# Three element-wise steps to GpSimd, and gamma by broadcast DMA instead of matmuls

## The chip, the cores and the metric

The kernel runs on one Trainium2 chip, on all 8 of its cores. Each core computes one batch element of 2048 rows by 1024 features and shares nothing with the others. The metric is the device time of the slowest core in microseconds (us).

## What is computed

A macaron layer: half a feed-forward step, a retention block, half a feed-forward step, each behind a layer norm and with a residual sum. The feed-forward quantizes its input and its weight in blocks of 32 to a grid of six-bit values.

```python
def _L0_ffn_ref(x, weight, bias):
    xq, xs = _mx_quantize(x2)      # blocks of 32: scale = max|block| / 7.5, nearest grid value
    wq, ws = _mx_quantize(w2)
    xd = (xq * xs[..., None]).reshape(x2.shape)
    wd = (wq * ws[..., None]).reshape(w2.shape)
    return xd @ wd.T + bias

def _retention(X, Wq, Wk, Wv):     # 8 heads of 128
    gammas = 1.0 - jnp.exp2(-5.0 - jnp.arange(H))
    scores = einsum('bhnd,bhmd->bhnm', q, k) / sqrt(DH)
    decay = where(diff >= 0, exp(log(gammas) * diff), 0.0)
    ret = einsum('bhnm,bhmd->bhnd', scores * decay, v)
    return group_norm(ret)

x = x + 0.5 * ffn(layernorm(x))
h = layernorm(x)
x = x + (silu(h @ W_G) * retention(h)) @ W_O
x = x + 0.5 * ffn(layernorm(x))
```

The decay gamma^(n-m) is split: row n of q is multiplied by gamma^n / sqrt(DH), row m of k by gamma^-m, and the causal mask does the rest.

## The kernel before, in words

Everything lives in one SBUF tensor of bytes, `arena`, of which the program cuts views; so nearly every row of the profile reads `arena<-arena`. The PSUM tiles are `psc` (four slots of 128x512 f32), `pbig` (128x1024 f32) and `pt0`, `pt1` (transposes). One Python function, `emit`, is run once per engine and emits that engine's share; the order on every engine is the order in which `emit` is written, and semaphores are counted (`v` for VectorE, `s` for ScalarE, `t` for TensorE, `wa` to `wd` for loads). All operations pass through one helper, so all have line L60; groups are told apart by operation, tile and shape.

The stages, one after the other:

- **Weight quantization** (`ffn_sublayer(build_wdt=True)`, first loop): the feed-forward weight in 8 blocks of 128 rows. Beside it ScalarE sums the layer-norm statistics of x.
- **First feed-forward loop**: 16 rows (a row is 128 rows of x by 1024 features), each quantized, transposed and multiplied by the weight.
- Layer norm, transposes of the normed x into `tt_sb`, x spilled to DRAM.
- **Projections**: `load_weight` casts a weight to bf16, `project_featmajor` makes q and k with features on the partitions, `project_rowmajor` makes v and the gate.
- Heads (scores, retention, group norm), output projection, and the **last feed-forward loop** with its stores.

A row `rc` of a feed-forward loop, as VectorE runs it: `q_stageA(rc)` (block maxima, scales, scaled x), then step B2 of the row before (`q_B2`, lines 300 to 325: rounding correction in four operations, then three tensor_tensors that add the correction, multiply by the grid step and multiply by the block scale into bf16), then `ffn_evac(rc-2)` (PSUM plus residual, lines 456 to 464), then step B1 of this row (`q_B1`, lines 275 to 293: six operations that find the grid step from the square). ScalarE's order in the same row is: square (`q_yy`), cast to integer (`q_cast`, after B1), the next row's centred x (`x_d`), the eight copies of the transposes of row `rc-1` out of `pt`. TensorE transposes row `rc-1` and multiplies it: 16 matmuls of 128x512 and 4 for the bias, into half of `psc`. The weight loop has the same steps without the eviction; ScalarE has two layer-norm chunks between cast and copies there. Buffers of consecutive rows alternate; B1 and B2 share the scratch `rb_buf` / `cm_buf`.

`project_featmajor` works through 8 heads. For a head it needs gamma on all 128 partitions (`gam_sb`, two buffers). `rows_dma` loads one row of 2048 as two bf16 halves (`hi` and `lo`); `build_gamma` spreads them over the partitions with matmuls against a row of ones into `pbig`, and ScalarE copies `pbig` to `gam_sb`, half a row at a time. Then 4 pieces of 8 matmuls each go to the four slots of `psc`, and VectorE multiplies each piece by gamma into q or k. Gamma of head `hc+2` is built after the pieces of head `hc`:

```python
                gam_done.append(c.cnt["v"])
                if hc + 2 < H:
                    build_gamma(hc + 2)
                    if hc + 4 < H:
                        rows_dma(hc + 4)
```

Of the kernel before, what the change touches and what calls it, by code (L numbers as in the profile page):

```python
# [16 lines left out]
S = 2048  # L17
# [14 lines left out]
SEMS = ("ld", "g", "v", "s", "t", "wa", "wb", "wc", "wd", "ga", "gb")  # L32
# [51 lines left out]
def build_program(stop_after="full"):  # L84
# [6 lines left out]
    qsch_dr = nc.dram_tensor("qsch", [H, S], BF16, kind="ExternalInput").ap()  # L91
    qscl_dr = nc.dram_tensor("qscl", [H, S], BF16, kind="ExternalInput").ap()
    ksch_dr = nc.dram_tensor("ksch", [H, S], BF16, kind="ExternalInput").ap()
    kscl_dr = nc.dram_tensor("kscl", [H, S], BF16, kind="ExternalInput").ap()
# [52 lines left out]
    hrow_sb = [vbf(O_G + 16384, S), vbf(O_G + 20480, S)]  # L147
    lrow_sb = [vbf(O_G + 24576, S), vbf(O_G + 28672, S)]
# [45 lines left out]
    def emit(c: Ctx):  # L194
# [80 lines left out]
        def q_B1(p, yy_s):  # L275
            c.wait("vector", "s", yy_s)
            c.op("vector", "tensor_scalar", qb2, qb1, 4.0, 0.125,
                 ALU.is_ge, ALU.mult).inc("v")
            c.op("vector", "tensor_scalar", rb_buf, qb1, 16.0, 0.25,
                 ALU.is_ge, ALU.mult).inc("v")  # L280
            c.wait("vector", "v")
            c.op("vector", "scalar_tensor_tensor", qb2, qb2, 0.125, rb_buf,
                 ALU.add, ALU.add).inc("v")
            c.wait("vector", "v")
            c.op("vector", "tensor_scalar", rb_buf, rb_buf, 24.0, 12.0,
                 ALU.mult, ALU.add).inc("v")
            c.wait("vector", "v")
            c.op("vector", "scalar_tensor_tensor", rb_buf, qb2, -32.0, rb_buf,
                 ALU.mult, ALU.add).inc("v")
            c.wait("vector", "v")  # L290
            c.op("vector", "tensor_tensor", qby_y[p], qby_y[p], rb_buf,
                 ALU.mult).inc("v")
            return c.cnt["v"]
# [45 lines left out]
        def ffn_sublayer(build_wdt, emit_out=False):  # L339
# [5 lines left out]
            global qby_y, rb_buf, cm_buf  # L345
            if build_wdt:
                qby_y = [qby, qb3]
                rb_buf = qb0
                cm_buf = qb0
# [14 lines left out]
                def w_B2(k):  # L364
                    xg = wtr[k - 2] if k >= 2 else 0
                    wxd[k] = q_B2(k % 2, wcast[k], ffntmp, wdrow_sb[k % 2], xg)

                def w_tr(k):
                    c.wait("tensor", "v", wxd[k])
# [7 lines left out]
                for jc in range(KC):  # L377
# [3 lines left out]
                    c.wait("vector", wsem, dma_here[jc])  # L381
                    wy[jc] = q_stageA(jc % 2, wst_sb[jc % 2], None)
# [3 lines left out]
                    wtq[jc] = q_B1(jc % 2, wyy[jc])  # L386
# [20 lines left out]
            rb_buf = wst_sb[0]  # L407
            cm_buf = wst_sb[0]
            sd = {}; xy = {}; xyy = {}; xtq = {}; xcast = {}; xxd = {}
            tr_done = {}  # L410
# [3 lines left out]
            def x_d(rc, guard_v):  # L414
                c.wait("scalar", "v", guard_v)
                c.op("scalar", "activation", db[rc % 2], x_sb[:, rc, :],
# [3 lines left out]
            def x_B2(k):  # L420
                xg = tr_done[k - 2] if k >= 2 else 0
                xxd[k] = q_B2(k % 2, xcast[k], db[(k + 1) % 2],
                              xdrow_sb[k % 2], xg)

            def x_tr(k):
                c.wait("tensor", "v", xxd[k])
# [47 lines left out]
            for rc in range(RC):  # L474
                if _PARANOID:
                    c.fence()
                c.wait("vector", "s", sd[rc])
                xy[rc] = q_stageA(rc % 2, db[rc % 2], ln_rstd[:, rc:rc + 1])
# [5 lines left out]
                xtq[rc] = q_B1(rc % 2, xyy[rc])  # L484
# [87 lines left out]
        pbig_sq = [0]  # L572

        def project_featmajor(dst, hi_dr, lo_dr):
            piece = []
            gam_done = []
            row_t = {}
            ld_h = {}
            ld_l = {}
            gam_sh = {}  # L580

            def rows_dma(h):
                sh = "wa" if h % 2 == 0 else "wb"
                sl = "wc" if h % 2 == 0 else "wd"
                if h >= 2:
                    c.wait("sync", "t", row_t[h - 2])
                c.wait("sync", sh)
                c.op("sync", "dma_start", out=hrow_sb[h % 2][0:1, :],
                     in_=hi_dr[h:h + 1, :]).inc(sh, 16)
                ld_h[h] = c.cnt[sh]  # L590
                c.wait("sync", sl)
# [382 lines left out]
```

How the kernel before makes its waits and increments, by code:

```python
    def inc(self, sem, n=1):  # L42
        self.ctx.cnt[sem] += n
        if self.inst is not None:
            self.inst.then_inc(self.ctx.sems[sem], n)
        return self
# [16 lines left out]
    def wait(self, eng, sem, val=None):  # L63
        v = self.cnt[sem] if val is None else val
        if v <= 0:
            return
        if self.cur == eng:
            getattr(self.nc, eng).wait_ge(self.sems[sem], v)
```

## Time and profile before

| what | value |
|---|---|
| median of the timed runs | 1974.85 us (2 runs, 1973.31 to 1976.39) |
| profiled execution | 1902.95 us |
| its span on the slowest core | 1901.4 us |
| spans of the 8 cores | 1882.6 to 1901.4 us |
| VectorE (DVE) busy | 990.7 us, 52% |
| TensorE (PE) busy | 895.3 us, 47% |
| ScalarE (ACT) busy | 573.3 us, 30% |
| GpSimd (POOL) busy | 29.7 us, 2% |
| chain that ended last | PE 43%, DVE 24%, ACT 13%, issue 11%, DMA 6% |

The span runs from the first to the last instruction of the core; what is left of the execution's time lies around it. Busy shares are means over stages that have different limits, so a stage is read by its own stretch. GpSimd does no arithmetic in this kernel: it issues DMAs.

### The profile page before, as it was taken

To read this page: it belongs to the slowest core of one execution; us is meant where nothing else is said; L and a number is where in the kernel's file an instruction comes from. 1 tells how busy PE (TensorE), PEld (TensorE's weight loads), DVE (VectorE), ACT (ScalarE), POOL (GpSimd) and SP (SyncE) were. 2 spreads that over 40 slices of the span, in tenths; PEclk is the share of its full clock that TensorE was granted. 3 is DMA by queue.
4 is the path that set the end of the run, shared out by engine and by line. 5 is a ranking of instruction groups with operands and counts; after the bars stand their busy time and mean duration, and the time that the engine had idled before them with its cause. 6 is when DMAs were issued, how large, how long until landed. Compare 5 with 4: busy or idle time off the path is not lost.

```text
span 1901.4 us, 15736 instructions; the slowest of 8 cores (1882.6 to 1901.4 us)
## 1 busy us (share of the span) xinstructions
PE 895.3 (47%) x4032; PEld 372.6 (20%) x4032; DVE 990.7 (52%) x1289; ACT 573.3 (30%) x1446; POOL 29.7 (2%) x53
## 2 busy tenths in 40 slices
PE   0011254444606384885966555554444703445345
PEld 0000011111102131232423332332222301111111
DVE  2997888888602122112001444544452228888884
ACT  0444222222186110110323444344440262222220
POOL 0000000000001000000000000000000100000000
PEclk9999966666555597677988777767676955666666
DMA  6101000000004202003020000000004400000000
GB/s 222 33 22 42 3 1 0 1 0 1 0 7 171 89 1 89 1 1 111 1 67 1 1 1 1 1 1 1 1 1 155 155 0 11 34 22 23 33 23 33
DMA packets 16804, 64.64 MB, mean 34 GB/s; under 512 B 1968, under 2 KB 1968, under 8 KB 16464
## 3 DMA queue, kind: packets, MB, share of 16 engines
q1 hardware_dynamic: 9664, 36.38, 6.0%
q0 software_dynamic: 7056, 27.27, 3.9%
q8 instruction: 38, 0.62, 0.1%
q14 instruction: 46, 0.38, 0.1%
HBM read 44.76 MB, written 18.87 MB: 33 GB/s over the span
## 4 chain that ended last, share of the span: by engine, by line
PE 43%; DVE 24%; ACT 13%; issue 11%; DMA 6%; SPq 1%; DVEq 1%; ACTq 0%; POOL 0%; POOLq 0%
PE psc L60 33%; DVE arena L60 24%; ACT arena L60 13%; PE pbig L60 6%; PE pt L60 4%; DMA arena<-wo 1%; DMA arena<-wf 1%; DMA arena<-wk 1%; DMA arena<-wq 1%; DMA arena<-wv 1%; SPq L60 1%; DMA arena<-wg 1%; DVEq L68 1%; ACTq L68 0%; ACT L60 0%
## 5 line engine op out<-in xcount | busy, mean ns | idle before, releaser
L60 PE MATMUL psc<-arena 128*128 128x512 bf16 (+1 forms) x2240 | 668.5, 452 | 85.4 <-DVE arena L60 66.3
L60 PE MATMUL pt<-arena 128*128 128x128 bf16 x576 | 136.6, 263 | 834.2 <-ACT arena L60 598.4
L60 PEld LDWEIGHTS psc<-arena 128*128 128x128 bf16 (+1 forms) x2240 | 230.1, 109 | 453.4 <-issue 309.2
L60 DVE TENSOR_SCALAR arena<-arena 128x1024 f32<-128x1024 f32 (+4 forms) x348 | 169.2, 506 | 206.7 <-ACT arena L60 153.8
L60 DVE TENSOR_TENSOR arena<-arena 128x1024 f32<-128x1024 f32 (+2 forms) x220 | 249.5, 1134 | 24.3 <-DVE arena L60 1.8
L60 DVE SCALAR_TENSOR_TENSOR arena<-arena 128x1024 f32<-128x1024 f32 (+3 forms) x211 | 240.4, 1139 | 30.0 <-ACT arena L60 7.8
L60 PEld LDWEIGHTS pt<-arena 128*128 128x128 bf16 x576 | 60.0, 104 | 921.3 <-issue 910.3
L60 DVE TENSOR_TENSOR arena<-psc,arena 128x128 bf16<-128x128 f32 (+1 forms) x192 | 81.5, 425 | 284.1 <-PE psc L60 283.0
L60 ACT ACTIVATE arena<-arena 128x1024 f32<-128x1024 f32 (+2 forms) x187 | 184.4, 987 | 144.3 <-DVE arena L60 135.0
L60 ACT CAST arena<-arena 128x1024 int32<-128x1024 f32 x40 | 41.8, 1046 | 502.0 <-DVE arena L60 502.0
L60 ACT COPY arena<-pt 128x128 bf16<-128x128 bf16 x576 | 138.4, 266 | 179.0 <-PE pt L60 174.9
L60 PE MATMUL pbig<-arena 128*128 128x128 bf16 (+1 forms) x1216 | 142.1, 254 | 77.3 <-DMA arena<-kscl 25.8
L60 ACT CAST arena<-psc 128x512 bf16<-128x512 f32 (+1 forms) x224 | 106.3, 497 | 142.8 <-PE psc L60 102.5
L60 PEld LDWEIGHTS pbig<-arena 128*128 128x128 bf16 (+1 forms) x1216 | 89.0, 103 | 144.4 <-issue 117.4
L60 DVE CAST arena<-arena 128x1024 bf16<-128x1024 f32 x42 | 29.1, 694 | 150.0 <-PE psc L60 57.8
L60 ACT COPY arena<-pbig 128x1024 f32<-128x1024 f32 x32 | 32.4, 1013 | 204.1 <-PE pbig L60 204.1
L60 DVE CAST arena<-psc 128x512 bf16<-128x512 f32 x96 | 66.3, 691 | 48.7 <-PE psc L60 46.7
L60 DVE SCALAR_TENSOR_TENSOR arena<-psc,arena 128x1024 f32<-128x1024 f32 x32 | 39.2, 1225 | 64.6 <-PE psc L60 54.2
L60 DVE TENSOR_REDUCE arena<-arena 128x32 f32<-128x1024 f32 x40 | 48.5, 1212 | 29.8 <-DMA arena<-wf 27.1
L60 ACT ACTIVATE arena<-pbig 128x128 f32<-128x128 f32 x128 | 35.6, 278 | 44.7 <-DVE arena L60 33.9
L60 DVE TENSOR_TENSOR arena<-arena,psc 128x1024 f32<-128x1024 f32 x16 | 19.5, 1221 | 40.0 <-PE psc L60 37.7
L60 ACT ACTIVATE arena<-psc 128x512 bf16<-128x512 f32 x32 | 19.0, 598 | 33.8 <-PE psc L60 33.8
(15 smaller groups left out, 134.3 us busy)
## 6 DMA issues: line engine op xcount, KB each, us to landing
arena<-x SPq DMA_DIRECT2D x4, 2048.0 KB, 21.1
xspill<-arena POOLq DMA_DIRECT2D x16, 512.0 KB, 3.0
arena<-xspill POOLq DMA_DIRECT2D x16, 512.0 KB, 3.9
out<-arena POOLq DMA_DIRECT2D x16, 512.0 KB, 3.1
arena<-wf SPq DMA_DIRECT2D x8, 512.0 KB
arena<-wq SPq DMA_DIRECT2D x8, 512.0 KB
arena<-wk SPq DMA_DIRECT2D x8, 512.0 KB
arena<-wv SPq DMA_DIRECT2D x8, 512.0 KB
```

The lines of the kernel that those rows point to most:

```text
L60: inst = getattr(getattr(self.nc, eng), name)(*a, **k)
L68: getattr(self.nc, eng).wait_ge(self.sems[sem], v)
```

## The change

It has two parts.

In the feed-forward, step B2 is cut in two. `q_B2a` keeps the first four operations on VectorE. `q_gq` runs the last three tensor_tensors on GpSimd, counted by a new semaphore `gq`; the transposes and the buffers' next writers wait for `gq` where they waited for `v`. Operands are moved so that the two engines don't share scratch: the grid step lies in two buffers (`s_par`), and B1 works in place on the square (`qb1`). With that, one pair of tensor_scalars in B1 and one in B2a, which stood without a wait in between, get one.

In the projections `build_gamma`, `rows_dma` and the split into halves go. Gamma comes as one f32 row of 2048 by a DMA that reads the row 128 times, one copy for each partition, into the same two buffers. It is issued by SyncE, for head `hc` once VectorE has finished head `hc-2`, and it is the multiply on VectorE that waits for it, not TensorE.

```diff
-        def q_B1(p, yy_s):
+        def q_B1(p, yy_s, k, q_g):
+            sbuf = s_par[k % 2]
             c.wait("vector", "s", yy_s)
-            c.op("vector", "tensor_scalar", qb2, qb1, 4.0, 0.125,
-                 ALU.is_ge, ALU.mult).inc("v")
-            c.op("vector", "tensor_scalar", rb_buf, qb1, 16.0, 0.25,
+            c.wait("vector", "gq", q_g)
+            c.op("vector", "tensor_scalar", sbuf, qb1, 4.0, 0.125,
                  ALU.is_ge, ALU.mult).inc("v")
             c.wait("vector", "v")
+            c.op("vector", "tensor_scalar", qb1, qb1, 16.0, 0.25,
+                 ALU.is_ge, ALU.mult).inc("v")
...
-        def q_B2(p, cast_s, scratch, out_bf, xd_guard_t):
+        def q_B2a(p, cast_s, scratch, sc_guard_g):
             c.wait("vector", "s", cast_s)
             c.wait("vector", "v")
-            if xd_guard_t:
-                c.wait("vector", "t", xd_guard_t)
+            c.wait("vector", "gq", sc_guard_g)
             c.op("vector", "scalar_tensor_tensor", scratch, qbi, -1.0,
                  qby_y[p], ALU.mult, ALU.add).inc("v")
             c.wait("vector", "v")
             c.op("vector", "tensor_scalar", qby_y[p], scratch, 0.5, None,
                  ALU.is_gt).inc("v")
-            c.op("vector", "tensor_scalar", cm_buf, scratch, -0.5, -1.0,
+            c.wait("vector", "v")
+            c.op("vector", "tensor_scalar", scratch, scratch, -0.5, -1.0,
                  ALU.is_le, ALU.mult).inc("v")
             c.wait("vector", "v")
-            c.op("vector", "scalar_tensor_tensor", scratch, qbi, 0.0,
+            c.op("vector", "scalar_tensor_tensor", qby_y[p], qbi, 0.0,
                  qby_y[p], ALU.bypass, ALU.add).inc("v")
-            c.wait("vector", "v")
-            c.op("vector", "tensor_tensor", scratch, scratch, cm_buf,
-                 ALU.add).inc("v")
-            c.wait("vector", "v")
-            c.op("vector", "tensor_tensor", scratch, scratch, qb2,
-                 ALU.mult).inc("v")
-            c.wait("vector", "v")
+            return c.cnt["v"]
+
+        def q_gq(p, k, na_v, scratch, out_bf, tr_guard_t):
+            c.wait("gpsimd", "v", na_v)
+            c.op("gpsimd", "tensor_tensor", qby_y[p], qby_y[p], scratch,
+                 ALU.add).inc("gq")
+            c.wait("gpsimd", "gq")
+            c.op("gpsimd", "tensor_tensor", scratch, qby_y[p], s_par[k % 2],
+                 ALU.mult).inc("gq")
+            c.wait("gpsimd", "gq")
+            if tr_guard_t:
+                c.wait("gpsimd", "t", tr_guard_t)
             sclb = q_scl2[p].unsqueeze(2).broadcast_to([128, 32, 32])
-            c.op("vector", "tensor_tensor", b32(out_bf), b32(scratch), sclb,
-                 ALU.mult).inc("v")
-            return c.cnt["v"]
+            c.op("gpsimd", "tensor_tensor", b32(out_bf), b32(scratch), sclb,
+                 ALU.mult).inc("gq")
+            return c.cnt["gq"]
...
             def x_tr(k):
-                c.wait("tensor", "v", xxd[k])
+                c.wait("tensor", "gq", xxd[k])
...
                 if rc + 2 < RC:
-                    x_d(rc + 2, xxd[rc - 1] if rc >= 1 else xy[rc])
+                    x_d(rc + 2, xna[rc - 1] if rc >= 1 else xy[rc],
+                        xxd[rc - 1] if rc >= 1 else 0)
...
-        def project_featmajor(dst, hi_dr, lo_dr):
+        def project_featmajor(dst, sc_dr):
...
             for hc in range(H):
-                shalf = gam_sh[hc]
+                gsem = "wa" if hc % 2 == 0 else "wb"
+                if hc >= 2:
+                    c.wait("sync", "v", gam_done[hc - 2])
+                c.wait("sync", gsem)
+                c.op("sync", "dma_start", out=gam_sb[hc % 2],
+                     in_=sc_dr[hc:hc + 1, :].partition_broadcast(128)).inc(gsem, 16)
+                ld_here = c.cnt[gsem]
...
                     c.wait("vector", "t")
-                    c.wait("vector", "s", shalf[nb // 2])
+                    c.wait("vector", gsem, ld_here)
...
-                if hc + 2 < H:
-                    build_gamma(hc + 2)
-                    if hc + 4 < H:
-                        rows_dma(hc + 4)
```

How instructions move, at three places. First VectorE in one settled row of a feed-forward loop, before: block maxima (TENSOR_REDUCE), scales, then B2 from the second of the two operations in the fourth line to the three tensor_tensors, the eviction (`psc,arena`), and the beginning of B1.

```order
L60 TENSOR_REDUCE arena<-arena 128x32
L60 TENSOR_SCALAR arena<-arena 128x32 x2
L60 RECIPROCAL arena<-arena 128x32
L60 SCALAR_TENSOR_TENSOR arena<-arena 128x1024 x2
L60 TENSOR_SCALAR arena<-arena 128x1024 x2
L60 SCALAR_TENSOR_TENSOR arena<-arena 128x1024
L60 TENSOR_TENSOR arena<-arena 128x1024 x3
L60 SCALAR_TENSOR_TENSOR arena<-psc,arena 128x1024
L60 TENSOR_SCALAR arena<-arena 128x1024 x2
```

The same row on VectorE after the change:

```order
L60 TENSOR_REDUCE arena<-arena 128x32
L60 TENSOR_SCALAR arena<-arena 128x32 x2
L60 RECIPROCAL arena<-arena 128x32
L60 SCALAR_TENSOR_TENSOR arena<-arena 128x1024 x2
L60 TENSOR_SCALAR arena<-arena 128x1024 x2
L60 SCALAR_TENSOR_TENSOR arena<-arena 128x1024
L60 SCALAR_TENSOR_TENSOR arena<-psc,arena 128x1024
L60 TENSOR_SCALAR arena<-arena 128x1024 x2
```

The three tensor_tensors between B2 and the eviction are gone; the eviction follows B2 directly. On GpSimd, which had only DMA issues, the first weight blocks now read as follows, with what each waits for: `v` is VectorE's semaphore, `gq` GpSimd's own, `t` TensorE's.

```order
L60 TENSOR_TENSOR arena<-arena 128x1024 [waits v]
L60 TENSOR_TENSOR arena<-arena 128x1024 [waits gq] x2
L60 TENSOR_TENSOR arena<-arena 128x1024 [waits v]
L60 TENSOR_TENSOR arena<-arena 128x1024 [waits gq] x2
L60 TENSOR_TENSOR arena<-arena 128x1024 [waits v]
L60 TENSOR_TENSOR arena<-arena 128x1024 [waits gq]
L60 TENSOR_TENSOR arena<-arena 128x1024 [waits gq,t]
```

The three operations of a block run one after the other, the first after VectorE's part of B2. Last, TensorE from the end of the first feed-forward loop into the Q projection, before: `pt` are transposes, `pbig` the matmuls that spread gamma, `psc` with x32 one head of a projection.

```order
L60 MATMUL psc<-arena 128x512 x20
L60 MATMUL pt<-arena 128x128 x128
L60 MATMUL pbig<-arena 128x512 x16
L60 MATMUL psc<-arena 128x512 x32
L60 MATMUL pbig<-arena 128x512 x8
L60 MATMUL psc<-arena 128x512 x32
L60 MATMUL pbig<-arena 128x512 x8
L60 MATMUL psc<-arena 128x512 x32
```

And after the change, up to the heads:

```order
L60 MATMUL psc<-arena 128x512 x20
L60 MATMUL pt<-arena 128x128 x8
L60 MATMUL psc<-arena 128x512 x20
L60 MATMUL pt<-arena 128x128 x128
L60 MATMUL psc<-arena 128x512 x1030
L60 MATMUL pbig<-arena 128x128 x8
```

The matmuls of all four projections follow one another on TensorE with nothing of another kind between them.

## Rows read from the trace of the kernel before

**Rows 1.** Busy time of each engine by stage, granted TensorE clock, DMA share.
```profile
core 7: us, PE busy (x) PEld busy (x) DVE busy (x) ACT busy (x) POOL busy (x), PEclk, DMA share, GB/s
36.00:182.00 146.00, 14.58 (x64) 6.68 (x64) 126.55 (x137) 68.28 (x145) 0.00 (x0) 1.00 0.07 22
182.00:525.00 343.00, 150.70 (x448) 47.23 (x448) 279.91 (x311) 77.75 (x178) 0.67 (x1) 0.67 0.02 6
...
640.00:735.40 95.40, 80.23 (x320) 30.81 (x320) 22.14 (x32) 16.21 (x16) 0.00 (x0) 0.88 0.01 1
...
757.70:870.50 112.80, 97.80 (x320) 34.90 (x320) 22.14 (x32) 16.20 (x16) 0.00 (x0) 0.74 0.00 1
...
892.00:949.50 57.50, 57.23 (x256) 25.39 (x256) 0.00 (x0) 18.26 (x32) 0.00 (x0) 0.97 0.06 19
...
1554.00:1901.40 347.40, 150.08 (x448) 47.19 (x448) 278.74 (x304) 75.84 (x175) 11.71 (x16) 0.62 0.06 25
```
**Rows 2.** Timeline, VectorE, two x rows: start, us, operation, [idle before <-releaser].
```profile
331.04 1.28 DVE L60 TENSOR_SCALAR arena<-arena 128x1024 f32<-128x1024 f32 x2
...
335.89 1.23 DVE L60 TENSOR_TENSOR arena<-arena 128x1024 f32<-128x1024 f32 x1
...
344.98 3.88 DVE L60 TENSOR_TENSOR arena<-arena 128x1024 f32<-128x1024 f32 x3
349.32 1.23 DVE L60 SCALAR_TENSOR_TENSOR arena<-psc,arena 128x1024 f32<-128x1024 f32 x1 [0.46 <-PE psc L60]
350.46 1.28 DVE L60 TENSOR_SCALAR arena<-arena 128x1024 f32<-128x1024 f32 x2
...
370.86 1.23 DVE L60 SCALAR_TENSOR_TENSOR arena<-psc,arena 128x1024 f32<-128x1024 f32 x1 [2.58 <-PE psc L60]
```
**Rows 3.** The same stretch of the timeline, ScalarE's cast and TensorE's matmuls.
```profile
321.09 8.64 PE L60 MATMUL psc<-arena 128*128 128x512 bf16 x20 [0.61 <-ACT arena L60]
...
337.20 1.05 ACT L60 CAST arena<-arena 128x1024 int32<-128x1024 f32 x1 [15.41 <-DVE arena L60]
...
342.62 6.53 PE L60 MATMUL psc<-arena 128*128 128x512 bf16 x20 [0.61 <-ACT arena L60]
```
**Rows 4.** Timeline, one row of the weight loop, VectorE and ScalarE.
```profile
80.75 1.23 DVE L60 TENSOR_TENSOR arena<-arena 128x1024 f32<-128x1024 f32 x1
...
89.41 3.88 DVE L60 TENSOR_TENSOR arena<-arena 128x1024 f32<-128x1024 f32 x3
...
91.05 1.06 ACT L60 ACTIVATE arena<-arena 128x1024 f32<-128x1024 f32 x1
93.21 1.29 DVE L60 TENSOR_SCALAR arena<-arena 128x1024 f32<-128x1024 f32 x2
```
**Rows 5.** Timeline, Q projection, TensorE around the gamma matmuls.
```profile
642.56 1.86 PE L60 MATMUL pbig<-arena 1*128 1x512 bf16 x4 [25.41 <-DMA arena<-qscl]
...
662.26 1.03 PE L60 MATMUL pbig<-arena 1*128 1x512 bf16 x4
...
665.54 7.08 PE L60 MATMUL psc<-arena 128*128 128x512 bf16 x32
```
**Rows 6.** Timeline, start of the program: broadcast load of the bias and its first reader.
```profile
1.06 0.38 SPq L60 DMA_DIRECT2D arena<-bias  x1
...
5.18 0.69 DVE L60 CAST arena<-arena 128x1024 bf16<-128x1024 f32 x1 [3.87 <-DMA arena<-bias]
```
**Rows 7.** Groups of instructions by form: busy us, mean ns, idle before.
```profile
L60 ACT ACTIVATE arena<-arena 128x1024 f32<-128x1024 f32 x168 | 180.4, 1075 | 110.5 <-DVE arena L60 101.2 <-ACT arena L60 0.7
L60 DVE TENSOR_TENSOR arena<-arena 128x1024 f32<-128x1024 f32 x145 | 177.7, 1225 | 16.2 <-DVE arena L60 1.4
```
**Rows 8.** Timeline, last feed-forward loop: GpSimd's store issues beside VectorE and alone.
```profile
1596.35 1.28 DVE L60 TENSOR_SCALAR arena<-arena 128x1024 f32<-128x1024 f32 x2
1597.04 0.72 POOL L60 DMA_DIRECT2D out<-arena  x1 [93.04 <-DVE arena L60]
...
1884.60 0.53 POOL L60 DMA_DIRECT2D out<-arena  x1 [19.87 <-DVE arena L60]
```

More of the change, by code:

```diff
@@ L31 @@
 ENGS = ("sync", "vector", "scalar", "tensor", "gpsimd")
[L32 removed]
+SEMS = ("ld", "g", "v", "s", "t", "gq", "wa", "wb", "ga", "gb")
 class _I:
@@ L364, in w_B2 @@
                 def w_B2(k):
-                    xg = wtr[k - 2] if k >= 2 else 0
-                    wxd[k] = q_B2(k % 2, wcast[k], ffntmp, wdrow_sb[k % 2], xg)
+                    na = q_B2a(k % 2, wcast[k], ffntmp,
+                               wxd[k - 1] if k >= 1 else 0)
+                    wxd[k] = q_gq(k % 2, k, na, ffntmp, wdrow_sb[k % 2],
+                                  wtr[k - 2] if k >= 2 else 0)
                 def w_tr(k):
-                    c.wait("tensor", "v", wxd[k])
+                    c.wait("tensor", "gq", wxd[k])
                     transpose_1024(wdrow_sb[k % 2],
@@ L381, in ffn_sublayer @@
                     c.wait("vector", wsem, dma_here[jc])
+                    c.wait("vector", "gq", wxd[jc - 2] if jc >= 2 else 0)
                     wy[jc] = q_stageA(jc % 2, wst_sb[jc % 2], None)
@@ L385, in ffn_sublayer @@
                         w_B2(jc - 1)
-                    wtq[jc] = q_B1(jc % 2, wyy[jc])
+                    wtq[jc] = q_B1(jc % 2, wyy[jc], jc,
+                                   wxd[jc - 2] if jc >= 2 else 0)
                     wcast[jc] = q_cast(jc % 2, wtq[jc])
@@ L412, in ffn_sublayer, with x_d @@
             mm_done = {}
-            def x_d(rc, guard_v):
+            def x_d(rc, guard_v, guard_g=0):
                 c.wait("scalar", "v", guard_v)
+                if guard_g:
+                    c.wait("scalar", "gq", guard_g)
                 c.op("scalar", "activation", db[rc % 2], x_sb[:, rc, :],
@@ L477, in ffn_sublayer @@
                 c.wait("vector", "s", sd[rc])
+                c.wait("vector", "gq", xxd[rc - 2] if rc >= 2 else 0)
                 xy[rc] = q_stageA(rc % 2, db[rc % 2], ln_rstd[:, rc:rc + 1])
@@ L570, in load_weight @@
             c.wait("tensor", "v")
-        pbig_sq = [0]
-        def project_featmajor(dst, hi_dr, lo_dr):
+        def project_featmajor(dst, sc_dr):
             piece = []
             gam_done = []
[L577 to L591, printed above, removed]
-                c.op("sync", "dma_start", out=lrow_sb[h % 2][0:1, :],
-                     in_=lo_dr[h:h + 1, :]).inc(sl, 16)
-                ld_l[h] = c.cnt[sl]
-            def build_gamma(h):
-                c.wait("tensor", "wa" if h % 2 == 0 else "wb", ld_h[h])
-                c.wait("tensor", "wc" if h % 2 == 0 else "wd", ld_l[h])
-                shalf = []
-                for half in range(2):
-                    c.wait("tensor", "s", pbig_sq[0])
-                    for cc in range(2):
-                        cols = half * 1024 + cc * 512
-                        c.op("tensor", "matmul",
-                             pbig[:, cc * 512:cc * 512 + 512], ones_row,
-                             hrow_sb[h % 2][0:1, cols:cols + 512],
-                             start=True, stop=False, skip_group_check=True)
-                        ins = c.op("tensor", "matmul",
-                                   pbig[:, cc * 512:cc * 512 + 512], ones_row,
-                                   lrow_sb[h % 2][0:1, cols:cols + 512],
-                                   start=False, stop=True,
-                                   skip_group_check=True)
-                        ins.inc("t")
-                    c.wait("scalar", "t")
-                    if h >= 2 and half == 0:
-                        c.wait("scalar", "v", gam_done[h - 2])
-                    c.op("scalar", "copy",
-                         gam_sb[h % 2][:, half * 1024:half * 1024 + 1024],
-                         pbig[:]).inc("s")
-                    pbig_sq[0] = c.cnt["s"]
-                    shalf.append(c.cnt["s"])
-                gam_sh[h] = shalf
-                row_t[h] = c.cnt["t"]
@@ L966 @@
     for b in range(8):
-        m = dict(x=X[b], bias=bias, qsch=qsch, qscl=qscl, ksch=ksch,
-                 kscl=kscl, m128=m128, ident=ident)
+        m = dict(x=X[b], bias=bias, qsc=qsc, ksc=ksc, m128=m128, ident=ident)
         m.update(ws)
```

61 lines of the change are left out of this document (24 added, 37 removed).

## The prediction

> **What bounds the kernel now.** I read the table of stages first, then one row of the feed-forward loop on VectorE, then what ScalarE and TensorE do in the same row, then the weight loop, then the gaps in the projections. The profiled execution took 1902.95 us (span 1901.4), 72 us under the median of the timed runs, 1974.85. I form differences inside the profile and subtract them unscaled from 1974.85, since no row says which stages the timed runs spend the 72 us in.
>
> The stages [rows 1]: weight quantization 36 to 182 us, first feed-forward loop 182 to 525, Q projection 640 to 735.4 (95.4 us), K projection 757.7 to 870.5 (112.8 us), V projection 892 to 949.5 (57.5 us), last feed-forward loop 1554 to 1901.4. Q, K and V each push 256 matmuls of 128x512 through TensorE; Q and K have 64 small ones more. V does it at a granted clock of 0.97 of the upper level (2.4 GHz), Q has 0.88, K 0.74.
>
> In the two x loops VectorE looks full (280 of 343 us busy), but it isn't what closes the loop. After its three tensor_tensors of a row it waits for TensorE before the PSUM eviction: 0.46 us in one row, 2.58 us in the next [rows 2]. The closed path is: step B1 ends at 337.12 (335.89 + 1.23) [rows 2], ScalarE casts at 337.20, the matmuls of the row before start at 342.62 after eight transposes and last 6.53 us [rows 3], the eviction follows at 349.32, B1 at 350.46 [rows 2]. Every other row the matmuls take 8.64 us instead [rows 3]. So the row is 19.4 or 21.5 us, 40.96 us for the two (331.04 to 372.00, the latter being 370.86 + 1.14, the eviction's step to B1). Only B1 and the eviction of VectorE are on that path; step B2 lies beside ScalarE and TensorE.
>
> In the weight loop it is the other way, narrowly: ScalarE has the square ready at 92.11 (91.05 + 1.06), and VectorE, back to back with the three tensor_tensors from 89.41, begins B1 at 93.21 [rows 4]. VectorE bounds that row by 1.1 us.
>
> **The projections.** Removed are 128 matmuls that spread gamma, 32 copies by ScalarE and the 32 small row loads. In Q the first gamma matmul starts at 642.56, 25.41 us after the last work of TensorE, and each later head costs TensorE 3.28 us (662.26 to 665.54), since both halves share one PSUM tile that ScalarE must empty in between [rows 5]. After the change TensorE has 256 matmuls without a gap, as V has them. V's 57.5 us [rows 1] plus the last multiply and its step to the next load (0.7 + 0.2 us) is 58.4. Q gains 95.4 - 58.4 = 37.0, K gains 112.8 - 58.4 = 54.4, together 91.4 us.
> Against that stand the broadcasts, 1 MB per head. The nearest row is the broadcast of the bias, half as large: issued at 1.06, its reader starts at 5.18 [rows 6], so 4.1 us, and some 8 us for 1 MB by doubling. TensorE can fill four PSUM slots (a head, 32 matmuls) before it needs the first gamma: 7.2 us at V's pace (57.5 / 8), 13.8 us at that of a long x row (32 x 8.64 / 20). Two broadcasts start together, so the first may be some 1.5 us late: 3 us for Q and K. Afterwards a broadcast is issued when VectorE has finished a head and is needed two heads' evictions later, with a head of matmuls (7.2 us) and about half a head of free slots between: about 11 us against 8. I take a gain of 91.4 - 3 = 88 us; the bounds are 91 (no late gamma) and 53 (a broadcast of 16 us, so about (16 - 11) / 2 = 2.5 us for each of 14 heads, 35 us more). The queue of SyncE has nothing else in these stages: the next weight load waits for the whole stage anyhow.
>
> **Moving three tensor_tensors to GpSimd.** There are 40 rows (8 of weights, 32 of x). VectorE loses 3.88 us in each [rows 2, 4]. B1 and B2 get one wait more between two tensor_scalars that now write one after the other: 0.2 us, the step between dependent operations against back-to-back ones.
> The price p of one such operation on GpSimd is in no row. From both sides: 1.07 us, a one-input pass of ScalarE over the same 1024 elements, and 2.45 us, two passes of VectorE's 1.225 us, as if each input took a pass of its own [rows 7]. I take 2.1 us, two passes of ScalarE, since the two-input case is nearest to two passes.
> Whether GpSimd and VectorE hold each other up is the second unknown. One row bears on it: GpSimd's store issue takes 0.72 us where it starts under VectorE's pair of tensor_scalars and 0.53 us where VectorE is idle, and the pair itself keeps its 1.28 us [rows 8]. So they do share something, and GpSimd waited about 0.2 us. I take it that they work in turns. The bounds are no hindrance and turns with p = 2.45.
> The Trainium skill, "SBUF — State Buffer", section "Who interferes with whom", says that a VectorE operation with two SBUF inputs, or one in a two-port mode, and a GpSimd operation that reads SBUF exclude each other for the whole instruction. The 0.72 against 0.53 us of [rows 8] agrees in kind; no run yet shows it for arithmetic.
>
> x row, counted from the end of B1: VectorE ends its shortened B2 at 8.1 (344.98 - 337.12 = 7.86, + 0.2). GpSimd runs 8.2 to 10.3, 10.4 to 12.5, 12.6 to 14.7. The first two fall into VectorE's wait for TensorE. B1 would start at 13.3 (350.46 - 337.12) in a short row and 15.4 in a long one. The third operation holds it until 14.7 in the short row: 1.3 + 0.2 = 1.5 us; in the long one only 0.2. That is 0.85 us on average, 12 us over 14 settled rows, twice: 24 us. The 3.88 us taken from VectorE gives nothing back here, because the eviction still waits for TensorE. ScalarE's next write and the transposes wait for GpSimd, but not before the cast some 20 us on; GpSimd is done at 14.7. In the last loop each store issue stands behind the three operations in GpSimd's queue and nobody waits for it but the end.
> Weight row, from the end of B1 at 81.98 (80.75 + 1.23): B2's first part ends at 7.6 (89.41 - 81.98 = 7.43, + 0.2). GpSimd: 7.7 to 9.8, then 9.9 to 12.0. B1 is ready at 10.2, when the square is; it waits until 12.0, runs one tensor_scalar to 12.7, waits for the third operation to 14.8, and ends at 20.2, against a row of 17.3 before. That is 2.9 us in 7 rows, 20 us, and 2.6 us at the end where the last block's chain is bare (3 x 2.1 + 0.2 - 3.88): 23 us. Without hindrance it would be -0.9 us a row (1.1 less 0.2), -4 us with the end.
>
> Sum: -88 + 24 + 23 = -41 us, 1861.9 for the profiled execution, **1934 us** for the median.
> The Trainium skill, "GPSIMD Engine Reference", section "Elementwise — side-by-side cycle accounting", gives 4497 ns for a tensor_tensor of 2048 fp32 elements and calls GpSimd about half as fast as VectorE. Half of that, 2.25 us, is an estimate for 1024; with it the sum would be some 10 us worse, 1944 us.
>
> **Rivals.**
> No hindrance: the store issue's 0.2 us speaks against it, VectorE's unchanged 1.28 us beside it speaks for it. -88 - 4 for the weights + 6 (0.2 us in 28 rows of x) = -86 us: 1889 us.
> Slower by GpSimd's price: with turns, from p = 2.5 on nearly all three operations stand in B1's way, and each 0.1 us of p costs 0.3 us in 40 rows, 12 us. At p = 3.1 a B1 of x ends at 23.7 instead of 19.4 or 21.5 (3.2 us in 28 rows, 90 us) and one of the weight loop at 23.1 instead of 17.3 (5.8 us in 7 rows, with the end 46 us): -88 + 136 = +48, 2023 us. Above p of about 2.7 the change loses. For it: broadcast scale and two input types; against it: 3.1 is above two passes of any row.
> Slow broadcasts: if 128 copies of one row come at half the bias's rate, the gain is 53 - 47 = 6 us: 1969 us. Against it stands [rows 6].
>
> **Chances.** Forecast (turns, p from 1.8 to 2.5, 1905 to 1970): 0.50, about half of it beyond 2%, which is also about what a measurement of this kernel tells from no change. No hindrance 0.25. GpSimd's price 0.12. Slow broadcasts 0.08, and 0.05 left for what I don't see. Faster 0.25 + 0.27 + some of the rest = 0.55; within 2% 0.35; slower 0.10. The range 1872 to 1985 leaves out a better clock in all stages and p near 3.
>
> **What would show it.** Q and K at 57 to 60 us each with granted clock near 0.97; VectorE's wait before the eviction grown from 0.46 and 2.58 us to above 3; x rows at 20.5 to 22 us; weight rows at 16.5 (no hindrance) or near 20 (turns). VectorE's groups at longer means than 0.69 and 1.23 us mean turns; GpSimd's mean gives p. I am wrong if x rows get clearly shorter (B2 was on the path), if Q stays above 70 us, or if p is above 2.7.

## The result, and the profile after

The changed kernel takes 1867.35 us (median of 11 runs). Its ratio to the kernel before, from runs of both on one chip, is 0.977, with a 95% interval of 0.974 to 0.980: 2.3% faster. The two runs shown ahead of the prediction and one more of the ten of the kernel before took 1973 to 1976 us, as an execution of 1974.93 us did in which four of the cores had a granted clock of 0.68 and four of 0.73, and all ratios here, and the time of the first experiment, leave such runs out. The other seven took 1902 to 1921 us, around the profiled 1902.95. The profiled execution of the changed kernel took 1867.05 us, its span is 1865.2 us: 36 us less in the span.

The table of stages of the changed kernel, cut where its own stages begin and end (the weight loop, the first x loop, Q, K, V, the last x loop); it answers to [rows 1]:

```profile
core 3: us, PE busy (x) PEld busy (x) DVE busy (x) ACT busy (x) POOL busy (x), PEclk, DMA share, GB/s
36.00:203.30 167.30, 14.57 (x64) 6.68 (x64) 124.91 (x111) 68.16 (x145) 55.37 (x24) 1.00 0.06 19
203.30:560.30 357.00, 146.19 (x448) 46.45 (x448) 243.21 (x263) 77.31 (x177) 109.06 (x49) 0.69 0.02 6
676.70:735.70 59.00, 57.96 (x256) 25.62 (x256) 22.05 (x32) 0.00 (x0) 0.00 (x0) 0.96 0.40 143
758.00:817.30 59.30, 58.30 (x256) 25.66 (x256) 22.04 (x32) 0.00 (x0) 0.00 (x0) 0.95 0.37 142
839.40:896.40 57.00, 56.86 (x256) 25.30 (x256) 0.00 (x0) 18.17 (x32) 0.00 (x0) 0.97 0.05 19
1503.70:1865.20 361.50, 146.05 (x448) 46.37 (x448) 242.35 (x256) 75.79 (x175) 120.28 (x64) 0.60 0.06 24
```

Q and K now have V's form: 256 matmuls, TensorE busy to within about 1 us, ScalarE with nothing to do, the clock at 0.95 and 0.96. In the first x loop 62 us of work left VectorE (16 rows of 3.88), its busy time fell by only 37 (279.9 to 243.2), GpSimd took on 109 us, and the loop grew all the same.

Where a step starts in both kernels gives the terms, each a difference of two starts in the timelines:

| term | predicted | measured | from |
|---|---|---|---|
| projections | -88 us | -88.7 us | first load of wq to first load of wv: 252.7, now 164.0 |
| weight loop | +23 | +21.3 | first block maximum of x: 185.45, now 206.72 |
| first x loop and layer norm | +12 | +14.2 | from there to the load of wq: 432.39, now 446.62 |
| last x loop | +12 | +14.2 | first block maximum to last store: 340.07, now 354.26 |
| stages between | 0 | +2.8 | the rest of the 36.2 |

Both columns of starts are of the slowest core, 7 before and 3 now. The 8 cores of the kernel before end 18.8 us apart (1882.6 to 1901.4), those of the changed kernel 5.6 (1859.6 to 1865.2), and by the medians of cores 0 to 3 and of cores 4 to 7 the span fell by 25 to 27 us only (1887.6 and 1888.9, now 1862.2 and 1862.4). In the stretches of Q and K in [rows 1] the granted clock of the kernel before lay between 0.80 and 0.91 and between 0.74 and 0.85 from core to core, and core 7 had the 0.74. So part of the 88.7 us is that the slowest core no longer has a slow K.

VectorE, ScalarE and GpSimd in a weight row of the changed kernel, in order of time (start, duration, engine, line, operation, output and input, count, and in brackets the idle time before it and its releaser). The row before is [rows 4]:

```profile
85.71 1.21 DVE L60 TENSOR_REDUCE arena<-arena 128x32 f32<-128x1024 f32 x1
...
93.46 4.83 POOL L60 TENSOR_TENSOR arena<-arena 128x1024 f32<-128x1024 f32 x2 [13.01 <-DVE arena L60]
94.85 1.06 ACT L60 ACTIVATE arena<-arena 128x1024 f32<-128x1024 f32 x1
96.09 5.07 DVE L60 TENSOR_SCALAR arena<-arena 128x1024 f32<-128x1024 f32 x2 [2.77 <-ACT arena L60]
98.50 2.11 POOL L60 TENSOR_TENSOR arena<-arena 128x1024 bf16<-128x1024 f32 x1 [0.20 <-POOL arena L60]
101.26 1.23 DVE L60 SCALAR_TENSOR_TENSOR arena<-arena 128x1024 f32<-128x1024 f32 x1
...
105.86 1.21 DVE L60 TENSOR_REDUCE arena<-arena 128x32 f32<-128x1024 f32 x1
```

The row is 20.15 us (85.71 to 105.86) against 17.3. The square is ready at 95.91, B1's two tensor_scalars start at 96.09 and are recorded with 5.07 us for what takes VectorE 1.28 us before [rows 8]. GpSimd's second operation ends at 98.29 and its third at 100.61; the pair ends 0.55 us after that. A record that starts on time and lasts four times as long is how a held instruction looks in this view: the 2.77 us in front of it is the wait for the square, and none is shown for GpSimd.

A short and a long x row of the changed kernel, the same view (before: [rows 2, 3]):

```profile
307.31 6.06 PE L60 MATMUL psc<-arena 128*128 128x512 bf16 x20 [0.61 <-ACT arena L60]
...
309.90 4.83 POOL L60 TENSOR_TENSOR arena<-arena 128x1024 f32<-128x1024 f32 x2 [14.23 <-DVE arena L60]
...
313.54 1.22 DVE L60 SCALAR_TENSOR_TENSOR arena<-psc,arena 128x1024 f32<-128x1024 f32 x1 [3.79 <-PE psc L60]
314.68 3.00 DVE L60 TENSOR_SCALAR arena<-arena 128x1024 f32<-128x1024 f32 x2
314.93 2.21 POOL L60 TENSOR_TENSOR arena<-arena 128x1024 bf16<-128x1024 f32 x1 [0.20 <-POOL arena L60]
...
327.97 9.02 PE L60 MATMUL psc<-arena 128*128 128x512 bf16 x20 [0.61 <-ACT arena L60]
...
330.56 4.82 POOL L60 TENSOR_TENSOR arena<-arena 128x1024 f32<-128x1024 f32 x2 [13.43 <-DVE arena L60]
...
335.59 1.91 POOL L60 TENSOR_TENSOR arena<-arena 128x1024 bf16<-128x1024 f32 x1 [0.20 <-POOL arena L60]
...
337.17 1.23 DVE L60 SCALAR_TENSOR_TENSOR arena<-psc,arena 128x1024 f32<-128x1024 f32 x1 [6.75 <-PE psc L60]
338.31 1.48 DVE L60 TENSOR_SCALAR arena<-arena 128x1024 f32<-128x1024 f32 x2
339.90 1.23 DVE L60 SCALAR_TENSOR_TENSOR arena<-arena 128x1024 f32<-128x1024 f32 x1
```

The time taken from VectorE went into its wait for TensorE before the eviction: 3.79 and 6.75 us, where it had been 0.46 and 2.58 [rows 2]. In the short row the third operation (314.93 to 317.14) lies on B1's pair, 3.00 us; in the long row it is over at 337.50, and the pair takes 1.48, its 1.28 and the 0.2 of the added wait. The two kinds no longer alternate: in the first x loop the matmuls take 6.0 to 6.8 us in ten rows and 8.6 to 9.0 in six, where the kernel before had eight of each.

The groups by form give the price of GpSimd and what VectorE's operations have lost (busy us, mean ns, then idle time before them); first the tensor_scalars of the kernel before, then the changed kernel:

```profile
L60 DVE TENSOR_SCALAR arena<-arena 128x1024 f32<-128x1024 f32 x200 | 131.1, 689 | 13.5 <-ACT arena L60 5.1
```

```profile
L60 DVE TENSOR_SCALAR arena<-arena 128x1024 f32<-128x1024 f32 x200 | 197.7, 988 | 39.9 <-ACT arena L60 22.2 <-DVE arena L60 0.9
L60 POOL TENSOR_TENSOR arena<-arena 128x1024 f32<-128x1024 f32 x80 | 188.9, 2361 | 636.5 <-DVE arena L60 630.8
...
L60 DVE SCALAR_TENSOR_TENSOR arena<-arena 128x1024 f32<-128x1024 f32 x112 | 145.0, 1294 | 12.4 <-DVE arena L60 0.5
...
L60 POOL TENSOR_TENSOR arena<-arena 128x1024 bf16<-128x1024 f32 x40 | 83.5, 2089 | 8.2 <-POOL arena L60 6.9 <-DVE arena L60 0.4
```

The price p is 2.36 us with f32 output and 2.09 with bf16 (1.91 where VectorE waits, as at 335.59), on average 2.27. The 200 tensor_scalars have a mean of 988 ns, before 689. That is 60 us more of recorded time for the same work.

The start of Q, where VectorE now waits for gamma instead of TensorE:

```profile
676.78 15.44 PE L60 MATMUL psc<-arena 128*128 128x512 bf16 x59 [24.17 <-DVE arena L60]
...
683.73 1.29 DVE L60 TENSOR_TENSOR arena<-psc,arena 128x512 bf16<-128x512 f32 x2 [7.31 <-DMA arena<-qsc]
```

And the broadcast in the page's table of DMA issues (KB each, median us from issue to landing):

```profile
arena<-qsc SPq DMA_DIRECT2D x8, 1024.0 KB, 4.9
```

TensorE runs on without a gap (its row is cut where the stretch shown ends, at 692) while VectorE waits 7.31 us for the first gamma, as four PSUM slots allow. Only the first head of Q and of K waits so.

### The profile page after: what moved, and what is told of

The parts are those of the page before. It is cut to its first block, busy times and chain, and to the rows that moved or that the text cites. A ratio compares the mean times of both kernels' runs of the same rounds, so it can differ in the third digit from the quotient of the medians.

```text
span 1865.2 us, 15515 instructions; the slowest of 8 cores (1859.6 to 1865.2 us)
## 1 busy us (share of the span) xinstructions
PE 827.9 (44%) x3904; PEld 358.0 (19%) x3904; DVE 916.3 (49%) x1169; ACT 540.3 (29%) x1414; POOL 302.1 (16%) x173
## 4 chain that ended last, share of the span: by engine, by line
PE 40%; DVE 25%; ACT 14%; issue 11%; DMA 6%; POOL 1%; SPq 1%; DVEq 1%; ACTq 1%; POOLq 0%
PE psc L60 32%; DVE arena L60 25%; ACT arena L60 14%; PE pt L60 4%; PE pbig L60 4%; POOL arena L60 1%; DMA arena<-wo 1%; DMA arena<-wf 1%; DMA arena<-wq 1%; DMA arena<-wk 1%; DMA arena<-wv 1%; SPq L60 1%; DVEq L68 1%; DMA arena<-wg 1%; ACTq L68 1%
## 5 line engine op out<-in xcount | busy, mean ns | idle before, releaser
L60 PE MATMUL psc<-arena 128*128 128x512 bf16 (+1 forms) x2240 | 641.6, 439 | 134.8 <-DVE arena L60 115.1
L60 POOL TENSOR_TENSOR arena<-arena 128x1024 f32<-128x1024 f32 (+1 forms) x120 | 272.4, 2270 | 644.7 <-DVE arena L60 631.2
L60 DVE TENSOR_SCALAR arena<-arena 128x1024 f32<-128x1024 f32 (+4 forms) x348 | 235.9, 678 | 238.5 <-ACT arena L60 177.1
L60 PEld LDWEIGHTS psc<-arena 128*128 128x128 bf16 (+1 forms) x2240 | 225.4, 107 | 474.4 <-issue 314.2
L60 DVE SCALAR_TENSOR_TENSOR arena<-arena 128x1024 f32<-128x1024 f32 (+3 forms) x211 | 246.2, 1167 | 29.0 <-ACT arena L60 8.3
L60 POOL DMA_DIRECT2D arena<-xspill x16 | 8.6, 538 | 796.9 <-ACT arena L60 727.5
L60 DVE TENSOR_TENSOR arena<-arena 128x1024 f32<-128x1024 f32 (+3 forms) x100 | 102.4, 1024 | 10.6 <-DVE arena L60 0.3
L60 PE MATMUL pbig<-arena 128*128 128x128 bf16 x1088 | 99.1, 230 | 2.9 <-ACT arena L60 0.4
L60 PEld LDWEIGHTS pbig<-arena 128*128 128x128 bf16 x1088 | 79.2, 104 | 42.5 <-issue 21.0
```

The lines of the kernel that those rows point to most:

```text
L60: inst = getattr(getattr(self.nc, eng), name)(*a, **k)
```

## The experiments

The theory to test is *turns*. By it, GpSimd's reading operations and VectorE's passes over SBUF hold each other up, the offloaded work comes back as held B1s, and the x rows never needed VectorE's time; the gain is all in gamma. The rivals: the x rows grew for another reason (the moved buffers, the extra waits), only VectorE's fast tensor_scalars are held, or the feed-forward loses because TensorE sits at its lower clock.

**One part alone.** First gamma alone, with the feed-forward as it was before.

```diff
+ project_featmajor and its loads of qsc, ksc as in the changed kernel
  q_B1, q_B2 and the loops as in the kernel before
```

> The kernel before with only the second part of the change: gamma by broadcast DMA, and the feed-forward all on VectorE as before. Theory (the broadcasts gain about 89 us and the GpSimd part loses about 50): the three feed-forward stages stay at their length of before (weight rows 17.3 us, x rows 20.5 us), Q and K take 59 us each, the span is near 1812 us, the ratio to before near 0.953, and it is faster than the full change by about 2.7%. Rival (the GpSimd part costs nothing, and the broadcasts gain only what the full change gained): the same as the full change, ratio near 0.98.

Measured: 1815.6 us, a span of 1814.1 us. The first x row starts at 184.90 (before 185.45), and Q and K are:

```profile
642.00:700.30 58.30, 56.87 (x256) 25.20 (x256) 21.84 (x32) 0.00 (x0) 0.00 (x0) 0.98 0.38 145
722.00:780.90 58.90, 57.57 (x256) 25.52 (x256) 21.93 (x32) 0.00 (x0) 0.00 (x0) 0.96 0.38 143
```

The kernel is 51 us shorter in its span than the full change. Measured as in the table above, but against this kernel, 21.8 of these are the weight loop (206.72 - 184.90), 11.9 and 14.6 the two x loops (here 434.7 and 339.7 us) and 2.7 the projections. Its first x loop is itself 2.3 us longer than that of the kernel before, though its instructions there are the same. A repetition gave the interval:

> The version with gamma by broadcast DMA alone once more, for an interval. Theory: ratio to before 0.950 to 0.956, the interval below that of the full change (0.974 to 0.980).

Measured: 1819.06 us, ratio 0.952 (0.948 to 0.955): better than the full change, whose interval ends at 0.974.

Then GpSimd alone, gamma as before.

```diff
+ q_B1, q_B2a, q_gq and the loops as in the changed kernel
  project_featmajor with build_gamma as in the kernel before
```

> The kernel before with only the first part of the change: the three tensor_tensors on GpSimd, gamma by matmuls as before. Theory (GpSimd and VectorE work in turns): weight rows near 20 us, x rows near 21.2 us, the span 45 to 52 us above before, ratio near 1.026. Rival (no hindrance, or the freed VectorE time counts): ratio 0.99 to 1.00.

Measured: 1966.56 us, ratio 1.031 (1.026 to 1.036). The part that was to relieve VectorE makes the kernel 3% slower by itself; the span of the profiled execution grew by 67.9 us (1901.4 to 1969.3), where 45 to 52 were expected. Its weight rows carry the mark of the full change:

```profile
97.19 5.08 DVE L60 TENSOR_SCALAR arena<-arena 128x1024 f32<-128x1024 f32 x2 [2.76 <-ACT arena L60]
```

Up to the load of wq it lost 36.7 us (617.84, now 654.49), close to the 21.3 + 14.2 of the full change. A further excess lies in Q, whose instructions are those of [rows 1]:

```profile
678.60:791.00 112.40, 97.70 (x320) 34.52 (x320) 22.13 (x32) 16.19 (x16) 0.00 (x0) 0.74 0.01 1
```

112.4 us at a granted clock of 0.74, before 95.4 at 0.88. These 17 us, 0.9% of the time, are enough to account for the parts' ratios adding to 0.983 while the whole has 0.977: without the gamma matmuls Q and K stay at 0.95 and above. In this run too the level differs from core to core (0.74 to 0.85 in the same stretch), and the time is that of the slowest. What decides it was not settled.

**Two operations instead of three on GpSimd.** By turns the hold must shrink by the operation that is gone. This kernel leaves out the multiply by the block scale; its second operation writes the bf16 row.

```diff
-            c.op("gpsimd", "tensor_tensor", scratch, qby_y[p], s_par[k % 2],
-                 ALU.mult).inc("gq")
...
-            c.op("gpsimd", "tensor_tensor", b32(out_bf), b32(scratch), sclb,
+            c.op("gpsimd", "tensor_tensor", out_bf, qby_y[p], s_par[k % 2],
                  ALU.mult).inc("gq")
```

> The full change with GpSimd's third operation left out: the multiply by the block scale is not computed, the second operation writes the bf16 row. Theory (in x rows it is the third operation that meets B1; in weight rows the second and the third): weight rows fall from 20.15 to about 18 us (15 us in 7 rows and 2 us at the end), x rows from 21.2 to 20.7 us (about 14 us in both loops), the span about 32 us under the full change, near 1833 us. Rival (the hold comes from the added waits or the moved buffers, not from the operations meeting): at most 5 us less.

Measured: ratio 0.957 (0.953 to 0.961), a span of 1825.5 us, 39.7 less than the full change (some 32 were expected) and still 11 above gamma alone. B1's pair in a weight row, with the GpSimd operation that lies on it, and in an x row:

```profile
92.61 2.34 POOL L60 TENSOR_TENSOR arena<-arena 128x1024 bf16<-128x1024 f32 x1 [0.20 <-POOL arena L60]
92.68 3.62 DVE L60 TENSOR_SCALAR arena<-arena 128x1024 f32<-128x1024 f32 x2 [2.76 <-ACT arena L60]
...
340.56 1.48 DVE L60 TENSOR_SCALAR arena<-arena 128x1024 f32<-128x1024 f32 x2
```

The pair falls from 5.07 to 3.62 us in weight rows and to 1.48 in x rows, while buffers and waits are those of the full change. So the hold follows GpSimd's operations, and not the moved buffers or added waits.

**The pair with two inputs.** If only the fast tensor_scalars were held, slower two-input operations in their place would go free. The grid step that this kernel forms is not the reference's.

```diff
-            c.op("vector", "tensor_scalar", sbuf, qb1, 4.0, 0.125,
+            c.op("vector", "scalar_tensor_tensor", sbuf, qb1, 4.0, qb1,
                  ALU.is_ge, ALU.mult).inc("v")
             c.wait("vector", "v")
-            c.op("vector", "tensor_scalar", qb1, qb1, 16.0, 0.25,
+            c.op("vector", "scalar_tensor_tensor", qb1, qb1, 16.0, qb1,
                  ALU.is_ge, ALU.mult).inc("v")
```

> The full change with B1's first two tensor_scalars replaced by scalar_tensor_tensors over the same 1024 elements with two inputs from SBUF; they compute something else, so the grid step and everything behind it are not the reference's. Theory (every VectorE operation with two SBUF inputs takes turns with GpSimd's operations, as the fast tensor_scalars do): in a weight row the pair lasts 6 us or more (5.07 us with tensor_scalars), and the span is 10 to 40 us above the full change. Rival (only the tensor_scalars' fast form is held): the pair lasts 2.6 us in the weight rows, the weight rows fall from 20.15 to about 17.7 us, and the span is 10 us above to 20 us under the full change.

Measured: 1921.64 us (one run). A weight row, then the same three operations where GpSimd is idle:

```profile
98.30 4.83 POOL L60 TENSOR_TENSOR arena<-arena 128x1024 f32<-128x1024 f32 x2 [13.54 <-DVE arena L60]
...
100.91 7.47 DVE L60 SCALAR_TENSOR_TENSOR arena<-arena 128x1024 f32<-128x1024 f32 x3 [2.76 <-ACT arena L60]
...
103.33 2.65 POOL L60 TENSOR_TENSOR arena<-arena 128x1024 bf16<-128x1024 f32 x1 [0.20 <-POOL arena L60]
...
331.58 3.87 DVE L60 SCALAR_TENSOR_TENSOR arena<-arena 128x1024 f32<-128x1024 f32 x3
```

7.47 us beside GpSimd, 3.87 without: two-input operations are held as well, by 3.6 us, so that rival falls. GpSimd is held too: its last operation takes 2.65 us, alone 1.91 (at 335.59 above). Hence both sides wait, which is what turns mean. The Trainium skill, "SBUF — State Buffer", section "Who interferes with whom", says the same of VectorE operations with two SBUF inputs or in a two-port mode, and the trace now agrees for arithmetic, with 7.47 against 3.87 us and 5.07 against 1.48. The time as a whole, 54 us above the full change where 10 to 40 were expected, is not a price of turns. Where GpSimd is idle the new pair with the operation behind it takes 3.87 us, the old one 2.82 (338.31 to 341.13 above), and both kinds of row grew by about that 1.05: weight rows from 20.15 to 21.22 us, x rows on average from 21.24 to 22.43 in the first loop. Over 40 rows that is more than 40 us; what else lies in the 54, a difference of two times that were taken apart, stays open.

**The path of an x row.** If the row is closed by cast, x_d, transposes, matmuls, eviction and B1, then x_d behind the transposes' copies should shorten it; this on top of gamma alone.

```diff
+                if rc >= 1:
+                    s_after = x_tr(rc - 1)
                 if rc + 2 < RC:
                     x_d(rc + 2, xxd[rc - 1] if rc >= 1 else xy[rc])
                 if rc >= 1:
-                    s_after = x_tr(rc - 1)
                     x_mm(rc - 1, s_after)
```

> The gamma-only version, and in the x rows ScalarE's centred x of row rc+2 stands behind the eight transpose copies instead of ahead of them. Theory (the x row is closed by cast, centred x, transposes, matmuls, eviction, B1, and VectorE has 0.46 us to spare in a short row and 2.6 us in a long one): the path loses 1.15 us, a short row gains 0.5 us and then is bound by VectorE, a long one 1.15 us; about 0.8 us in each of 28 rows, 22 us less than the gamma-only version, near 1790 us. Rival (VectorE bounds the x rows): 0 to 4 us less.

Measured: 1815.19 us, ratio 0.951 (0.949 to 0.954). No gain over gamma alone (0.952): a miss. One of its rows on TensorE and VectorE, then the first x loop in the table of stages, with gamma alone and in this run:

```profile
322.19 8.65 PE L60 MATMUL psc<-arena 128*128 128x512 bf16 x20 [0.61 <-ACT arena L60]
331.02 1.23 DVE L60 SCALAR_TENSOR_TENSOR arena<-psc,arena 128x1024 f32<-128x1024 f32 x1 [1.19 <-PE pt L60]
```

```profile
185.00:525.00 340.00, 153.02 (x448) 47.47 (x448) 277.30 (x303) 76.01 (x175) 0.00 (x0) 0.69 0.02 7
185.00:525.00 340.00, 163.91 (x448) 49.48 (x448) 277.60 (x304) 76.39 (x176) 0.32 (x1) 0.67 0.02 7
```

The matmuls take 8.5 to 9.0 us (0.43 us each, the 1.2 GHz level) in every row of this loop but the last, where gamma alone alternates between about 8.65 and 6.55 as before [rows 3]: TensorE's busy time in these 340 us rose from 153.0 with gamma alone to 163.9 us, for the same 448 instructions. The path became shorter, the matmuls slower, and the row stayed at 20.5 us.

So a run with 16 matmuls that nobody reads, after each row's own, to raise the granted clock:

```diff
                     x_mm(rc - 1, s_after)
+                    filler()     # 16 matmuls of 128x512 into pbig
```

> The version before this one (gamma by DMA, centred x late) with 16 matmuls of 128x512 on TensorE behind each x row's matmuls; they read the weight and write a PSUM tile that nobody reads in this stage. Theory (the 1.15 us that the late centred x took off the path of a row went into matmuls at the lower clock: 8.65 us in every row instead of 6.53 us in every second): with TensorE busy between the rows its clock stays up, the row's 20 matmuls last about 4.4 us, VectorE becomes the bound of the x row at about 19.0 us, and the span falls by 1.5 us in each of 30 rows, 45 us, to near 1770 us. Rival (the path of the row is not the matmuls' duration, or the clock does not rise): same as the version without them, 1815 us.

Measured: 1826.78 us, ratio 0.952 (0.948 to 0.957), a miss.

```profile
309.41 3.63 PE L61 MATMUL pbig<-arena 128*128 128x512 bf16 x16
318.14 0.43 PE L61 MATMUL pt<-arena 128*128 128x128 bf16 x2 [5.05 <-ACT arena L61]
321.31 8.65 PE L61 MATMUL psc<-arena 128*128 128x512 bf16 x20 [0.61 <-ACT arena L61]
```

The fillers run at the 2.4 GHz level (3.63 / 16 = 0.227 us each), but after them TensorE stands idle for 5 us, and the row's matmuls are back at 0.43 us. The same in the full change:

> The full change with the same 16 filler matmuls behind each x row's matmuls. Theory (turns): with matmuls of 4.4 us the eviction comes about 2 to 4 us earlier, but then B1 meets GpSimd's second and third operation instead of the third alone; the x row stays at 20.5 to 21.2 us, the span 0 to 20 us under the full change (1845 to 1865 us), although VectorE has 3.9 us less to do in each row than in the version with gamma by DMA alone. Rival (the GpSimd part is worth its 3.9 us once TensorE is out of the way): x rows near 17 us, span near 1740 us.

Measured: 1875.25 us, ratio 0.977 (0.974 to 0.981): no gain. One of its x rows:

```profile
329.11 6.47 PE L61 MATMUL psc<-arena 128*128 128x512 bf16 x20 [0.61 <-ACT arena L61]
```

The rows' matmuls are no faster for the fillers (6.0 to 9.0 us, as in the full change without them), so this run does not show what a higher level would be worth there. That the lower level is not what costs the full change its 50 us is in the stages: TensorE is busy for 146.19 us in its first x loop, in that of gamma alone for 153.02.

With 38 fillers, and a small one ahead of each transpose, TensorE has work for longer in front of the row's matmuls and between the transposes:

```diff
-_FILL = 16
+_FILL = 38
...
             for kc in range(KC):
                 pt = pt0 if kc % 2 == 0 else pt1
+                if fill is not None:
+                    fill()
```

> The version with 16 fillers, now with 38 behind each x row's matmuls and one of 128 columns ahead of each transpose, so that TensorE has work until its transposes begin and between them. Theory (the matmuls last 8.65 us because TensorE idles in the 5 us ahead of the transposes and between them, and starts the row at the lower clock): the granted clock in the x loops rises above 0.9, the 20 matmuls last 4.4 to 5 us, VectorE bounds the x row at about 19.0 us, the span is 30 to 45 us under that of the gamma-only version, near 1775 us. Rival (the matmuls' duration does not follow what TensorE did just before, or the fillers delay the transposes): 1815 us or more.

Measured: 1807.55 us, ratio 0.946 (0.942 to 0.951). The table of stages and a row:

```profile
185.00:525.00 340.00, 255.98 (x1123) 103.77 (x1146) 278.73 (x304) 84.21 (x188) 0.00 (x0) 0.90 0.02 7
```

```profile
314.81 6.18 PE L61 MATMUL psc<-arena 128*128 128x512 bf16 x20 [0.61 <-ACT arena L61]
320.92 8.43 PE L61 MATMUL pbig<-arena 128*128 128x512 bf16 x38
```

The clock in the x loop is 0.90, with the late x_d alone 0.67, and the matmuls take 4.6 to 6.2 us in most rows; the row is 19.4 us on average. On the same chip gamma alone took 1819.06 us, so the gain is 11 us, where 30 to 45 were expected. Some rows have no wait before the eviction any more, so VectorE closes them; others still show 8 to 9 us for the matmuls. How the missing part divides between the two stays open. It is the fastest version run. Its interval overlaps that of gamma alone, but its four times (1802 to 1811 us) all lie below those of gamma alone on the same chip (1816 to 1819).

## Why the prediction was right and wrong

**The projections: right.** -88.7 us against -88. Q is 59.0 and K 59.3 us (predicted 57 to 60). A broadcast lands in 4.9 us (median; the slowest of Q 8.7) where 8 were estimated by doubling the bias row [rows 6]; twice the bytes did not take twice the time. So the rival of slow broadcasts falls. In each stage VectorE still waits 7.31 us until its first gamma, but the four slots of PSUM hide that: TensorE has no gap, and the 3 us put in for late broadcasts did not come up.

**The weight loop: right.** 21.3 us against 23; 20.15 us a row against the 20.2 worked out. The steps are in the rows: the second operation holds B1's first tensor_scalar, the third its second. Part of the agreement is luck: GpSimd's first two operations take 4.83 us where 4.3 were taken, but the third follows 0.2 us behind them, where the working had it wait 0.7 us for the first tensor_scalar.

**The x loops: right in kind, 2 us short each.** The average row is 21.2 us, within the 20.5 to 22 named. VectorE's 3.88 us gave nothing back, and the waits before the eviction grew above 3 us, as stated. B1's pair grew by 1.7 us in the short row (1.5 by the working) and by the 0.2 of the added wait in the long one. In the last twelve full rows of the first loop the mean row went from 20.47 to 21.32 us, the 0.85 of the working. What is missing lies in the two rows before them (17.67 to 19.49 and 19.26 to 22.00 us): in the first of these GpSimd's three operations take 8.24 us in a row and one scalar_tensor_tensor beside them 3.17 instead of 1.23, and the second has its matmuls at the lower level, as gamma alone has (21.81 us).

**The price.** p was 2.27 on average, 2.1 had been chosen, inside the bounds of 1.07 and 2.45. The Trainium skill, "GPSIMD Engine Reference", section "Elementwise — side-by-side cycle accounting", had led to an estimate of 2.25, nearer than my two passes of ScalarE. The rival of p = 3.1 falls. The rival of no hindrance falls by the 5.07 and 3.00 us of B1's pair; under it the span would have been 45 us shorter, which is about where gamma alone lies.

**The step that failed** is the last one: "I form differences inside the profile and subtract them unscaled from 1974.85". The sum for the profiled execution, 1861.9 us, was 5 us off (1867.05). The median of two runs that it was carried to stood 72 us above that execution, and those two runs were not what the kernel takes as a rule (1902 to 1921 us in seven of ten). So the 1934 us were 67 us too high and the measured 1867.35 lies below the range's lower end of 1872, though the forecast ratio, 1934 / 1974.85 = 0.979, lies inside the measured interval. The range left out "a better clock in all stages". That is what the execution of 1974.93 us (0.68 on four cores) suggests for the other runs against those two, whose own clocks are not on record. The text had the warning, a profiled execution 72 us below both runs with no stage to put it to, and the range should have reached down to the sum on the profile's own basis, 1862 less the spread of the terms.

## What to carry to other kernels

Before work is moved off a full engine, follow the closed path of a row: an engine that is 80% busy and still waits once a row for another engine need not set the row, and here it didn't. Two-input and fast VectorE passes and GpSimd's reading operations took turns in these runs (7.47 against 3.87 us, 5.07 against 1.48), so GpSimd was a place for work only where VectorE waits anyhow; look for held instructions by their means, since no wait is shown. And where one execution and the timed runs lie apart by more than the change is worth, forecast a ratio and let the range contain both bases.

## What the hardware showed that I had not expected

In these x rows TensorE's level went with what it did before the row's matmuls. Alternating rows of 8.65 and 6.5 us, a shorter path with 8.65 in every row, and 4.6 to 6.2 us after a stretch with little idle time are the same 20 matmuls. Cutting 1 us out of the path in front of them gave nothing, as the slower matmuls took it back (163.9 us busy instead of 153.0); matmuls without a reader helped (1807.55 us, gamma alone on the same chip 1819.06) only when they reached up to the transposes.

A broadcast of one row of 2048 f32 to 128 partitions, 1 MB, lands in 4.9 us, while the 0.5 MB of a weight block takes 3.6 to 4.4 us in the same table of DMA issues. And a held GpSimd operation is as visible as a held VectorE one: 1.91 us alone (at 335.59), 2.65 beside two-input passes.
